# The clip after the binary network's gelu: from VectorE to GpSimd for images 0 to 10

## The diff under test

GpSimd gets a `tensor_scalar` (min, then max) on `hq` right after the reciprocal root of the third layer norm, with a wait on the gelu; VectorE no longer clips these images in the middle of its step. `hold` is a wait followed by an increment of a semaphore. The clips of images 11 to 14 are as they were.

```diff
@@ VectorE's step
                 if doing_m:
                     add_expert(n, j, 2)
-                if doing_b and not is_late(n, steady):
-                    for f in images_f:
-                        clip_h2(f, hq)
-                elif not doing_b and images_f:
+                if not doing_b and images_f:
                     clip_h2(images_f[0], y1[0])
                     group_out(g - 2, hp[1])
                     clip_h2(images_f[1], y1[1])
@@ GpSimd's step
                 if doing_b:
                     rsqrt(3, b)
+                if doing_b and not is_late(n, steady):
+                    for f in f_images(n, steady):
+                        hold(h2_gelu, f + 1)
+                        gp.tensor_scalar(hq[:, :, :], hq[:, :, :], CLIP, -CLIP, ALU.min, ALU.max).then_inc(h2_ready, 1)
                 if doing_a:
                     rsqrt(2, a)
```

## The computation

```python
def _quantize_activations_groupwise(x):      # five groups of three images; the 16th stays zero
    ...
    gamma = jnp.max(jnp.abs(ag))
    xq = xq.at[g * gs:(g + 1) * gs].set(jnp.clip(ag * QB / (gamma + EPS), -QB + EPS, QB - EPS))

def _bitlinear(x, W, b):
    y = jnp.einsum('btc,oc->bto', x, _binarize_weights_groupwise(W)) + b
    return _quantize_activations_groupwise(y)

x = x + _L0_conv_ref(_ln_c(x), L0_conv_w)           # 3x3 depthwise convolution
t = t + _L0_ffn_ref(_ln_t(t), ...)                  # four experts, the best two weighed
x = x + _L1_conv_ref(_ln_c(x))                      # ratio of window sums
h = jax.nn.gelu(_bitlinear(_ln_t(t), W1, b1), approximate=False)
x = t + _bitlinear(h, W2, b2)
```

## The kernel as it stood

| | |
|---|---|
| median of 3 runs | 817.15 us (816.15 to 819.32) |
| profiled execution, its own time | 816.51 us |
| its span in the trace | 814.5 us |
| TensorE (PE) busy | 783.0 us, 96% |
| VectorE (DVE) busy | 672.2 us, 83% |
| ScalarE (ACT) busy | 544.6 us, 67% |
| GpSimd (POOL) busy | 163.5 us, 20% |
| chain that ended last | PE 82%, DVE 8%, ACT 6% |

### Its profile

How to read it: one execution, slowest core, us unless ns; L and a number is a source line. 1 busy time by engine, 2 the same in 40 slices (tenths; PEclk the granted TensorE clock), 3 DMA queues, 4 the chain that set the end, 5 groups by cost and what they waited for, 6 DMA issues and landing times.

```text
span 814.5 us, 17716 instructions
## 1 busy us (share of the span) xinstructions
PE 783.0 (96%) x6421; PEld 743.7 (91%) x6421; DVE 672.2 (83%) x1747; ACT 544.6 (67%) x1423; POOL 163.5 (20%) x134
## 2 busy tenths in 40 slices
PE   9799999999999999999999999999999999999883
PEld 4699999999999999999999999899999999999772
DVE  6677888888889888888989898798989889756665
ACT  4457576767769495867849586684958678485550
POOL 4201130303121301203121120313112031210200
PEclk9899999999999999999999999999999999999786
DMA  7000000000000000000000000000000000000012
GB/s 146 1 1 2 1 16 2 16 2 16 1 17 2 16 2 13 3 2 19 14 16 16 17 16 2 24 12 16 17 7 25 2 16 17 1 16 2 15 46 59
DMA packets 29427, 12.88 MB, mean 16 GB/s; under 512 B 28726, under 2 KB 29209, under 8 KB 29338
## 3 DMA queue, kind: packets, MB, share of 16 engines
q1 hardware_dynamic: 29338, 11.71, 6.2%
HBM read 6.89 MB, written 4.82 MB: 14 GB/s over the span
## 4 chain that ended last, share of the span: by engine, by line
PE 82%; DVE 8%; ACT 6%; issue 2%; POOL 1%; DMA 0%; ACTq 0%; DVEq 0%; POOLq 0%
PE yp L530 27%; PE hp L503 8%; PE hp L504 7%; PE hp L505 7%; PE aux L575 6%; PE aux L544 5%; PE aux L550 5%; PE aux L494 3%; PE aux L569 2%; PE yp L525 2%; PE aux L570 2%; ACT xn L885 2%; PE aux L771 1%; DVE den L1189 1%; PE aux L770 1%
## 5 line engine op out<-in xcount | busy, mean ns | idle before, releaser
L530 PE MATMUL yp<-w2s,h 128*112 128x96 f32 x2688 | 322.0, 260 | 0.0
L818 ACT ACTIVATE h<-hp 128x448 f32<-128x448 f32 (+1 forms) x384 | 193.1, 503 | 186.9 <-PE hp L505 186.1
L530 PEld LDWEIGHTS yp<-w2s,h 128*112 128x112 f32 x2688 | 307.1, 178 | 3.5
L1421 POOL TENSOR_TENSOR ln_rstd<-ln_var,minus_half 112x7 f32<-112x7 f32 x63 | 112.2, 1782 | 419.4 <-DVE ln_var L1042 419.4
L503 PE MATMUL hp<-uh,w1h 97*128 97x448 f32 (+1 forms) x384 | 163.9, 427 | 0.0
L504 PE MATMUL hp<-ul,w1h 97*128 97x448 f32 (+1 forms) x384 | 131.6, 343 | 0.0
L505 PE MATMUL hp<-uh,w1l 97*128 97x448 f32 (+1 forms) x384 | 131.2, 342 | 0.0
L1065 DVE SCALAR_TENSOR_TENSOR conv<-xpad,taps,conv 96x784 f32<-96x784 f32 x124 | 127.6, 1029 | 3.3
L829 ACT ACTIVATE part<-yp,gates 112x96 f32<-112x96 f32 x448 | 117.0, 350 | 0.8 <-PE yp L530 0.8
L1155 DVE TENSOR_TENSOR tok<-tok,part 112x384 f32<-112x384 f32 (+1 forms) x128 | 70.3, 549 | 48.6 <-ACT part L829 45.7
L505 PEld LDWEIGHTS hp<-uh,w1l 97*128 97x128 f32 x384 | 72.5, 189 | 3.3
(11 more groups left out here) (151 smaller groups left out, 1196.5 us busy)
## 6 DMA issues: line engine op xcount, KB each, us to landing
tok<-in_x_dram SPq DMA_DIRECT2D x16, 294.0 KB, 3.2
out_dram<-y SPq DMA_DIRECT2D x15, 294.0 KB, 2.9
w_raw<-in_L_ffn_w_dram SPq DMA_DIRECT2D x1, 576.0 KB
w2s<-in_L_ffn_w_dram SPq DMA_DIRECT2D x1, 576.0 KB, 7.2
kst<-in_const_dram SPq DMA_DIRECT2D x1, 531.0 KB, 4.5
out_dram<-x SPq DMA_DIRECT2D x1, 294.0 KB, 2.9
fw_raw<-in_L_ffn_W_dram SPq DMA_DIRECT2D x2, 144.0 KB
fb2s<-in_L_ffn_b_dram SPq DMA_DIRECT2D x1, 42.0 KB, 7.3
```

The lines of the kernel that those rows point to most:

```text
L530: last = mm(yp[seg % 2][0:TP, i * CH:(i + 1) * CH], hbuf[k % 4][:, i * TP:(i + 1) * TP], w2s[:, e, c, :], start=False, stop=(c == HCH - 1) ...
L818: nc.scalar.activation(hbuf[k % 4][:, 0:wd], hp[k % 3][:, 0:wd], ACT.Gelu).then_inc(gelu_done, 1)
L1421: gp.tensor_tensor(rstd[k][:, :], var[k][:, :], minus_half[:, :], ALU.pow).then_inc(rstd_ready[k], 1)
```

## On the chip

Change in run time: +1.8%.

The changed kernel took 831.69 us (median of 4 runs, 830.33 to 833.34) against 816.65 us for the kernel before beside it (815.41 to 819.32): a ratio of 1.0181, 95% interval 1.0145 to 1.0216, or 15.0 us more. It is slower, by less than the 841 us forecast and inside the range.

A forecast was written before the change was run, and what follows sets the result against it. TensorE was taken as the bound; a 2.8 us clip less 0.36 us spare delays the transpose 2.4 us in ten steps, 24 us, giving 841 us against 816 us if the taps win; range 824 to 860.

The forecast's parts named there:

- TensorE is the bound: In the changed steps TensorE is busy 47.04 of 47.20 us; removing VectorE's 1.37 us clip alone gives almost nothing.
- The clip lands in the middle of the taps: GpSimd's clip starts at 441.30, amid taps running until 448.02; taps, reading two SBUF operands, stand still for the whole clip.
- The clip takes about 2.8 us on GpSimd: Clip of 2352 elements on GpSimd: 5.7 us at its addition's rate, about 2.8 us if one input costs half.
- The taps have 0.36 us to spare: Between taps and TensorE's transpose: 0.36 us slack, so the transpose is 2.4 us late in ten steps, 24 us.
- The other side: Taps win the shared port each time, GpSimd's clip waits, TensorE stays gapless: 816 us; chance of within 0.5% was 0.14.

## Looking back

### Why the prediction was right about the direction and too high by 9 us

The forecast was 841 us, range 824 to 860, against 831.69 us measured. The main cause of the measured 15.0 us: GpSimd's clip reads SBUF while VectorE runs the convolution's taps, which read two SBUF operands each; in ten steps one tap takes 2.80 us instead of 1.03, and TensorE, which had next to no gap in these steps, waits for the taps, 14.0 us in all. With the clip left out the kernel took as long as before (ratio 0.9994, 0.9979 to 1.0009); with the clip added on GpSimd and VectorE's clip kept it took 831.25 us; with GpSimd's clip moved behind the taps 818.04 us beside 818.61 us for the kernel before.

Step by step:

- *TensorE is the bound, and taking 1.37 us off VectorE in each step is worth almost nothing.* Right: the run without any of these clips shows it, and so does the one with the clip moved behind the taps (ratio 0.9995).
- *The clip lands in the middle of the taps, and a tap has to wait for it as an addition had waited before.* Right, and shown: in the kernel before, an addition of two SBUF operands took 1.40 us instead of 0.46 beside GpSimd's addition, and the taps do the same. With a fill of the same size, which reads nothing, added to the kernel before at the same moment, every tap stayed at 1.03 us. The Trainium skill, "SBUF — State Buffer", section "Who interferes with whom", states this split: a VectorE instruction with two SBUF inputs contends with a GpSimd instruction that reads SBUF, "not with one that only writes it". Both runs agree: a tap took 2.80 us beside the clip and 1.03 us beside the fill.
- *The clip takes about 2.8 us on GpSimd and the taps stand still for all of it.* This is the term that was mis-sized. The estimate took half the 2.4 ns per element of an addition with two inputs. Measured, the clip takes 2.15 us for image 10, where no taps run beside it, or 0.91 ns per element, so the addition's price per element is 2.6 times the clip's and not twice it. And not all of the clip stops the taps. In one step of the changed kernel, for instance, the tap in flight keeps its time and the clip's record is longer instead (2.62 us), so that 1.98 us of the clip are left when the next tap starts; that tap loses 1.77 us. The addition behind the forecast had shown as much: it lost 0.94 us, with 1.09 us of GpSimd's addition left.
- *The taps have 0.36 us to spare, so the transpose is 2.4 us late in ten steps, 24 us.* The spare time came out right on average, and that is partly luck: a tap held for 1.77 us made the transpose's weight load wait 1.38 us in that step and 1.40 us on average, so 0.37 us were absorbed. But 0.36 us had been read from one step, as the time from the last tap to the transpose's matmul; its weight load starts 0.21 us after the tap. The steps differ: the waits are 0.95 to 1.95 us, and in three of the ten steps the weight load had waited 0.11 to 0.18 us already in the kernel before, with nothing to spare. Together they are 14.0 us in place of 24. The taps were also said to run without a gap behind the gelu; an addition of 0.56 us stands among them, which changes nothing in the sum.
- *The other side, in which the taps win each time and the clip waits until they are over,* did not occur: in each of the ten steps the clip held one tap back, and in that step it let only the tap in flight pass. When the kernel was made to do just that, by a wait, it took 818.04 us beside 818.61: no change, as this side has it.

Of the 15.0 us, 1.0 us is not accounted for by these waits. The total is itself known no better than that: the kernel before had a median of 816.65 us in the four runs beside the changed kernel and 818.61 us in 25 later ones, against which the loss would be 13.1 us. No run was made for this rest.

### What to carry to other kernels

Before work goes to an idle GpSimd, look in the timeline at what VectorE does at that moment: if the work reads SBUF and VectorE's instruction reads two SBUF operands, one of them waits, and if VectorE's chain has little time to spare there, most of the wait lands on the bound engine (here 14.0 of the 17.7 us that the taps lost). The placement decides, not the sum of busy times: the same clip cost 15 us beside the taps and nothing when it started 6.7 us later, behind them. And where TensorE has next to no gap, relieving VectorE of work that TensorE does not wait for was worth nothing.

### What was not expected of the hardware

GpSimd's clip of 128 x 2352 values (two operations, one input) takes 2.15 us, while its addition of 112 x 672 values (two inputs) takes 1.62 us: 0.91 against 2.4 ns per element. So in this one-input work GpSimd is closer to VectorE, which takes 1.37 us for the same clip (1.6 times), than its additions suggest: VectorE takes 0.85 us for a two-input product of 112 x 672 values (1.9 times). The Trainium skill, "GPSIMD Engine Reference", section "Elementwise — side-by-side cycle accounting", has among its rates 1.03 cycles per element for a loop bound by its read and write ports and 2.6 for a two-input addition, at 1.2 GHz. By the first the clip would be an estimated 2.0 us, and the trace comes close with 2.15.
